# Eight-head transformer tower on one core: inverse sums spread through DRAM, queries of two heads in one matmul, and every add on GpSimd

## The chip, the cores and the metric

The kernel runs on one core of a Trainium2 chip. The metric is the device time of one execution in microseconds. Five engines take part: PE (TensorE, matmuls; its weight loads are listed as PEld), DVE (VectorE), ACT (ScalarE), POOL (GpSimd) and SP (SyncE, which here only issues DMAs). They run on their own and meet at semaphores.

## The reference

Images become 4 x 192 tokens of 64 numbers, with one class token ahead of each image: T = 193 positions. After a state-space layer, the part with most of the work is the product-key attention, for 8 heads:

```python
q = (x @ Wq).reshape(b, n, HEADS, DIM) * DIM ** (-0.5)
kv_scores, indices = _pk(x, Wq_pk, pk_keys)      # softmax over the 16 best of 64 x 64 sums
k = jnp.einsum('bnhk,bnhkd->bnhd', kv_scores, keys_table[ind])
v = jnp.einsum('bnhk,bnhkd->bnhd', kv_scores, values_table[ind])
sim = jnp.einsum('bihd,bjhd->bhij', q, k)        # then causal mask and softmax: attn
out = jnp.einsum('bhij,bjhd->bhid', attn, v)
return out.transpose(0, 2, 1, 3).reshape(b, n, HEADS * DIM) @ Wo
```

In `_pk` each token has 64 first and 64 second scores per head; a table entry (i, j) has the score first[i] + second[j], and the 16 best of the 4096 take part. A filter layer over 40 positions and a mixture of 8 experts follow.

## The kernel before

All numbers are float32. The 193 positions of four images are held flat, as FLAT = 769 columns (768 tokens and one class token that the images share), padded to WIDE = 770.

The kernel has three parts: a beginning up to about 67 us, the **head loop** up to about 517 us, and an end (filter and experts). The head loop runs over H = 8 heads and 2 * CH = 32 chunks of each. A chunk is 128 table entries: two of the 64 first scores by all 64 of the second. Instead of picking 16 entries, the kernel weighs all 4096: an entry whose score is below the token's cut gets the weight zero. Each chunk goes through these steps:

- `spread` (L390, SP) fetches two rows of scores from DRAM (`s1d`) and spreads them over 128 partitions, into one of NS = 8 slots of `sp_sb`. It is issued when the add of eight chunks before is done.
- The add, `d_sb` = `sp_sb` + first scores. In 28 chunks of a head it is one instruction on GpSimd (`add`, L523, instruction L528) that reads `s0r` in SBUF. In the four chunks with c % 8 == 1 (`on_vector`, L275) VectorE does it, in two instructions (L1034) that read the same scores in PSUM banks 2 and 3; they stand two chunks ahead of their use in VectorE's program. `d_sb` has ND = 4 slots; an add waits until the weighing of four chunks before is done (`w_ready`).
- `exps` (L727, ACT): the exponents, in two halves, L731, into PSUM.
- `weigh` (L1037, DVE): two instructions, L1041, which set to zero what is below the cut, into `w_sb` of NW = 4 slots.
- `gather` (L1379, PE): two matmuls with a table tile of keys and values as weights, L1387. They add up in banks 4 and 5 over the 32 chunks. In the trace each of these float32 matmuls has two records.

Between the chunks stand the steps of other heads, each engine in a fixed order that tables of chunk numbers set (lines 75 to 88). For the head before, `attend` (L1461 on PE, L720 on ACT, L1096 on DVE) runs the attention in two halves of two images, at chunks 0 to 15 and 16 to 31: `queries` (L1396), `key_scores` (L1403), `mask_scores` (L1058, four instructions on DVE), `prob_exps`, `values`, `turn_probs`, `output`, `to_residual`. For the next heads, `prepare` on DVE (L1102) finds the 16 best sums (`first_best`, `next_best`), and PE turns the first scores (`turn_first`, L1322). At the end of a head `normed_kv` (L1044) multiplies the gathered keys and values by the inverse of the sum of weights, `zb`, in three instructions (L1050, L1053, L1055); TensorE's first gather of the next head waits for it.

The **inverse sums** are made by `next_best` step 14 as `zinv`, tokens on partitions. `turn_z` (L1336) lays them along the columns and on all 128 partitions at once: matmuls of a broadcast column with the identity, three for each half and one for the class token (L1342, L1345), at chunks 1 and 6 (`Z_AT`). `z_out` (L664, ACT) copies bank 7 into `zb` at chunks 4 and 10.

The **queries** of one head are one matmul for each half (L1401), 64 rows by 386 columns, which ScalarE scales and copies into `q_sb` (L693). The last head's attention has no gathers around it and runs after the loop, step after step.

## Time and profile before

| | us |
|---|---|
| median of 3 runs | 610.18 (608.45 to 610.66) |
| the profiled execution | 611.75 |
| its span, first to last instruction | 610.0 |

| engine | busy, us | share of the span | instructions |
|---|---|---|---|
| PE | 559.0 | 92% | 2142 |
| DVE | 464.8 | 76% | 1596 |
| ACT | 382.5 | 63% | 875 |
| POOL | 398.5 | 65% | 317 |

"Busy" is the time in which at least one instruction of the engine ran. A group of instructions is given by its line, engine, operation, what it writes and reads, and its count; then its busy time, the mean duration of one in ns, and how long the engine was idle just before such instructions, with what ended most of that wait. The chain of work is followed back from the last instruction: at each step to what released it. A row in order of time has the start, the duration, what ran and how often, and in brackets the idle time before it and who ended it; neighbours of one line are merged into one row.

### The profile page before, as it was taken

The numbers are of one execution on the slowest core, as the hardware profiler recorded it, in microseconds if no ns is written. First come the engines' busy times: TensorE is split into PE (matmuls) and PEld (weight loads), VectorE is DVE, ScalarE is ACT, GpSimd is POOL, SyncE is SP. The second block draws the span as 40 slices with busy tenths as digits, with TensorE's granted clock in tenths as the row PEclk, the third lists the DMA queues.
The fourth block names the chain that finished last, engine by engine and source line by source line (L and its number), as shares of the span: only waits on it lengthen the run. The fifth ranks groups of instructions, "written<-read, shape, count | busy, mean of one in ns | idle before, by whom it ended". The sixth has DMA issues, their size and how long they took to land.

```text
span 610.0 us, 8520 instructions
## 1 busy us (share of the span) xinstructions
PE 559.0 (92%) x2142; PEld 327.4 (54%) x2142; DVE 464.8 (76%) x1596; ACT 382.5 (63%) x875; POOL 398.5 (65%) x317
## 2 busy tenths in 40 slices
PE   4689699999999999999999999999999999777695
PEld 3447365656466556555565655566555655633332
DVE  2356789989989999898899899998877786464411
ACT  3424576868686778777776867787776866420231
...
GB/s 221 1 2 89 283 246 259 308 303 242 281 253 265 266 267 263 255 264 263 280 245 272 254 268 258 269 263 251 277 274 279 202 219 9 79 1 1 0 0 13
DMA packets 48177, 122.62 MB, mean 201 GB/s; under 512 B 5504, under 2 KB 6176, under 8 KB 48000
## 3 DMA queue, kind: packets, MB, share of 16 engines
...
## 4 chain that ended last, share of the span: by engine, by line
PE 57%; DVE 25%; ACT 10%; issue 5%; POOL 2%; DMA 1%; DVEq 0%; ACTq 0%; POOLq 0%
PE ps L1387 33%; DVE rings L1041 11%; ACT ps L731 5%; PE ps L1502 3%; DVE rings L1034 2%; PE ps L1290 2%; DVE zbc L925 2%; PE ps L1401 1%; PE ps L1551 1%; ACT a L708 1%; PE ps L1534 1%; DVE zbc L353 1%; PE ps L1342 1%; PE ps L1416 1%; DVE a L1064 1%
## 5 line engine op out<-in xcount | busy, mean ns | idle before, releaser
L528 POOL TENSOR_TENSOR rings<-sp_sb,s0t 128x770 f32<-128x770 f32 x224 | 372.1, 1684 | 97.6 <-DVE rings L1041 71.7
L1387 PE MATMUL ps<-rings,tab_sb 128*128 128x384 f32 (+1 forms) x1024 | 364.8, 498 | 8.1 <-DVE rings L1041 4.2
L731 ACT ACTIVATE ps<-rings,eps_sb 128x384 f32<-128x384 f32 (+1 forms) x512 | 278.5, 576 | 109.3 <-DVE rings L1041 99.7
L1041 DVE SCALAR_TENSOR_TENSOR rings<-rings,ps 128x384 f32<-128x384 f32 (+1 forms) x512 | 260.1, 549 | 43.4 <-ACT ps L731 38.1
L1387 PEld LDWEIGHTS ps<-rings,tab_sb 128*128 128x128 f32 x1024 | 182.9, 190 | 140.7 <-DVE rings L1041 37.9
L1034 DVE TENSOR_TENSOR rings<-sp_sb,ps 128x384 f32<-128x384 f32 x64 | 32.2, 543 | 1.8 <-ACT s0t L657 1.8
L1502 PE MATMUL ps<-s0t 128*128 128x386 f32 x44 | 17.2, 543 | 3.2 <-ACT s0t L759 3.2
L772 ACT ACTIVATE sp_sb<-ps,bn 128x772 f32<-128x772 f32 x8 | 8.0, 995 | 19.4 <-PE ps L1534 12.0
L1186 DVE TENSOR_TENSOR sp_sb<-sp_sb 128x772 f32<-128x772 f32 x4 | 3.9, 963 | 20.1 <-ACT sp_sb L772 14.8
L925 DVE MATCH_REPLACE8 zbc<-zbc,kv 128x64 f32<-128x64 f32 x96 | 19.1, 207 | 0.0
L1290 PE MATMUL ps<-m_sb,x 64*128 64x256 f32 x48 | 18.0, 525 | 0.1
L921 DVE MAX8 zbc<-kv 128x8 f32<-128x64 f32 x96 | 15.8, 211 | 2.7 <-ACT kv L627 2.6
L353 DVE RECIPROCAL zbc<-zbc 64x386 f32<-64x386 f32 x4 | 10.2, 2558 | 8.0 <-ACT zbc L341 8.0
L1342 PEld LDWEIGHTS ps<-const_sb,zbc 128*128 128x128 f32 x96 | 13.7, 198 | 4.7 <-issue 0.9
L929 DVE MAX8 zbc<-zbc 128x8 f32<-128x64 f32 x98 | 16.0, 212 | 0.0
L1290 PEld LDWEIGHTS ps<-m_sb,x 64*128 64x128 f32 x48 | 11.5, 257 | 6.6 <-issue 4.0
L1502 PEld LDWEIGHTS ps<-s0t 128*128 128x128 f32 x44 | 8.9, 210 | 11.5 <-issue 7.4
L708 ACT ACTIVATE a<-a,amax 65x193 f32<-65x193 f32 x32 | 14.1, 441 | 0.0
L706 ACT ACTIVATE a<-a,amax 128x128 f32<-128x128 f32 x32 | 12.4, 387 | 2.6 <-DVE amax L1068 2.6
L1342 PE MATMUL ps<-const_sb,zbc 128*128 128x128 f32 x96 | 13.9, 282 | 0.0
L1062 DVE TENSOR_TENSOR a<-ps,const_sb 128x256 f32<-128x256 f32 x16 | 6.8, 422 | 9.3 <-PE ps L1416 9.2
L1401 PE MATMUL ps<-x2t,wqo_sb 64*64 64x386 f32 x32 | 13.5, 508 | 0.0
...
## 6 DMA issues: line engine op xcount, KB each, us to landing
sp_sb<-s1d SPq DMA_DIRECT2D x256, 385.0 KB, 4.3
...
s1d<-s0t SPq DMA_DIRECT2D x4, 385.0 KB, 4.8
...
out<-rest SPq DMA_DIRECT2D x2, 96.5 KB, 2.2
```

The lines of the kernel that those rows point to most:

```text
L353: link(nc.vector.reciprocal(lnw[:, 2, a:b], lnw[:, 2, a:b]))
L528: tt(d_sb[:, c % ND], sp_sb[:, c % NS], s0r[:, h % 2], ALU.add).then_inc(s.dp_ready, 1)
L708: last = nc.scalar.activation(a1[:, b], a1[:, b], ACT.Exp, bias=amax[0:T - TILE, 1, b:b + 1], accum_out=asum[0:T - TILE, 1, b:b + 1])
L731: nc.scalar.activation(ps[:, a, 0:hi - lo], d_sb[:, c % ND, lo:hi], ACT.Exp, bias=eps_sb[:, 2:3]).then_inc(s.e_ready, 1)
L925: last = nc.vector.match_replace(rest_sims[:, n, f], top[:, f, n, 0:8], lists[f], NEG)
L1034: last = nc.vector.tensor_tensor(d_sb[:, c % ND, lo:hi], sp_sb[:, c % NS, lo:hi], ps[:, 2 + a, 0:hi - lo], ALU.add)
L1041: nc.vector.scalar_tensor_tensor(w_sb[:, c % NW, lo:hi], d_sb[:, c % ND, lo:hi], 0.0, ps[:, a, 0:hi - lo], ALU.is_ge, ALU.mult).then_inc(s ...
L1290: last = mm(ps[:, bank, 256 * n:256 * n + 256].rearrange("p (k c) -> p k c", k=2), x2[:, lo:lo + TILE], m_sb[:].rearrange("d (k c) -> d k ...
L1342: last = mm(ps[:, 7, n * TILE:(n + 1) * TILE], zinv[:, 3 * half + n:3 * half + n + 1].broadcast_to([128, 128]), ident, start=True, stop=True)
L1387: last = mm(ps[:, 4 + a, 0:hi - lo], tab_sb[:, c // GRP, c % GRP], w_sb[:, c % NW, lo:hi], start=(c == 0), stop=(c == 2 * CH - 1))
L1401: mm(ps[0:D, q, 0:2 * T], wqo_sb[0:D, h], x2t[:, lo:hi], start=True, stop=True).then_inc(s.q_done, 1)
L1502: last = mm(ps[:, a, 0:2 * T], firw[:, k].rearrange("p s d -> p (s d)"), xpad[:, 2 * a:2 * a + 2, FAR - 2 * k:FAR - 2 * k + T], start=(k = ...
```

## The change

Three edits, made together:

1. **Inverse sums.** `turn_z` becomes one transpose of `zinv` at chunk 1: 7 rows (six tiles of tokens, one row that holds the class token) by 128 columns. ScalarE copies them to a small tile `zt` after chunk 3. SP stores `zt` to DRAM (`zd`), in two DMAs, ahead of chunk 13's spread, and, behind chunk 17's spread, spreads `zd` over 128 partitions into `zb`. `normed_kv` waits for that DMA.
2. **Queries.** For an even head one matmul with two heads' weights gives 128 rows: the head's own and the next head's. ScalarE copies both, to the two halves of a `q_sb` of double size. For an odd head nothing is done.
3. **Adds.** VectorE's adds go; GpSimd does all 32 of a head.

```diff
-EZ_AT, Z_AT, Z_OUT_AT, S0_AT, S0_OUT_AT = 20, (1, 6), (4, 10), (24, 25), (27, 28)
+EZ_AT, Z_AT, Z_OUT_AT, Z_STORE_AT, Z_LOAD_AT, S0_AT, S0_OUT_AT = 20, 1, 3, 12, 17, (24, 25), (27, 28)
...
+        zt = sb("zt", [NTILE + 1, 128])
+        zd = nc.dram_tensor("zd", (1, WIDE), F32, kind="Internal").ap()
...
-        q_sb = sb("q_sb", [D, NB, T])
+        q_sb = sb("q_sb", [D, 2, NB, T])
...
+            def store_z(h):
+
+                sp.wait_ge(s.z_out, h + 1)
+                if h:
+                    sp.wait_ge(s.z_in, 16 * h)
+                sp.dma_start(zd[:, 0:CLS].rearrange("a (n t) -> (a n) t", n=NTILE), zt[0:NTILE]).then_inc(s.z_stored, 16)
+                sp.dma_start(zd[:, CLS:FLAT], zt[NTILE:NTILE + 1, h:h + 1]).then_inc(s.z_stored, 16)
+
+            def spread_z(h):
+                sp.wait_ge(s.z_stored, 32 * (h + 1))
+                if h:
+                    sp.wait_ge(s.acc_read, 2 * h + 2)
+                sp.dma_start(zb[:, 0:FLAT], zd[:, 0:FLAT].broadcast_to([128, FLAT])).then_inc(s.z_in, 16)
...
             for h in range(H):
                 for c in range(2 * CH):
-                    if not on_vector(c):
-                        add(h, c)
+                    add(h, c)
...
-            def z_out(h, half):
-                act.wait_ge(s.z_done, 2 * h + half + 1)
-                n = 384 + half
-                nc.scalar.copy(zb[:, 384 * half:384 * half + n], ps[:, 7, 0:n]).then_inc(s.z_out, 1)
+            def z_out(h):
+                act.wait_ge(s.z_done, h + 1)
+                if h:
+                    act.wait_ge(s.z_stored, 32 * h)
+                nc.scalar.copy(zt[:], ps[0:NTILE + 1, 7, 0:128]).then_inc(s.z_out, 1)
...
             def queries_out(h, a, q=6):
-                act.wait_ge(s.q_done, 2 * h + a + 1)
-                nc.scalar.mul(q_sb[:, 2 * a:2 * a + 2].rearrange("p b t -> p (b t)"), ps[0:D, q, 0:2 * T],
-                              float(D) ** -0.5).then_inc(s.q_ready, 1)
+                if h % 2:
+                    return
+                act.wait_ge(s.q_done, h + a + 1)
+                for e in range(2):
+                    last = nc.scalar.mul(q_sb[:, e, 2 * a:2 * a + 2].rearrange("p b t -> p (b t)"), ps[e * D:(e + 1) * D, q, 0:2 * T],
+                                         float(D) ** -0.5)
+                last.then_inc(s.q_ready, 1)
...
-            def add(h, c):
-                dve.wait_ge(s.w_ready, 2 * (h * 2 * CH + c) + 2)
-                dve.wait_ge(s.s0_out, 2 * h + 2)
-                dve.wait_ge(sp_in[c % NS], 16 * (h * (2 * CH // NS) + c // NS + 1))
-                for a, (lo, hi) in enumerate(SPLIT):
-                    last = nc.vector.tensor_tensor(d_sb[:, c % ND, lo:hi], sp_sb[:, c % NS, lo:hi], ps[:, 2 + a, 0:hi - lo], ALU.add)
-                last.then_inc(s.dv_ready, 1)
-
...
-                dve.wait_ge(s.z_out, 2 * h + 2)
+                dve.wait_ge(s.z_in, 16 * (h + 1))
...
-            def turn_z(h, half):
-                if half == 0:
-                    pe.wait_ge(s.next_done, NEXT_STEPS * (h + 1))
+            def turn_z(h):
+
+                pe.wait_ge(s.next_done, NEXT_STEPS * (h + 1))
                 if h:
-                    pe.wait_ge(s.sc_ready if half else s.res_att, 2 * (h - 1) + 1)
-                for n in range(3):
-                    last = mm(ps[:, 7, n * TILE:(n + 1) * TILE], zinv[:, 3 * half + n:3 * half + n + 1].broadcast_to([128, 128]), ident,
-                              start=True, stop=True)
-                if half:
-                    last = mm(ps[:, 7, 384:385], zinv[0:H, NTILE:NTILE + 1].broadcast_to([H, 128]), ident[0:H, h:h + 1],
-                              start=True, stop=True)
-                last.then_inc(s.z_done, 1)
+                    pe.wait_ge(s.res_att, 2 * (h - 1) + 1)
+                nc.tensor.transpose(ps[0:NTILE + 1, 7, 0:128], zinv, ident).then_inc(s.z_done, 1)
...
+                if h % 2:
+                    return
                 lo, hi = HALF_T[a]
-                mm(ps[0:D, q, 0:2 * T], wqo_sb[0:D, h], x2t[:, lo:hi], start=True, stop=True).then_inc(s.q_done, 1)
+                mm(ps[:, q, 0:2 * T], wqo_sb[0:D, h:h + 2].rearrange("p h d -> p (h d)"), x2t[:, lo:hi], start=True, stop=True
+                   ).then_inc(s.q_done, 1)
```

TensorE, from the queries at the start of the second head on, in the kernel before (L1401 queries, L1387 gathers, L1342 inverse sums, L1413 and L1416 key scores):

```order
123 L1401 MATMUL ps<-x2t,wqo_sb 64x386
124 L1387 MATMUL ps<-rings,tab_sb 128x384
125 L1387 MATMUL ps<-rings,tab_sb 128x386
126 L1387 MATMUL ps<-rings,tab_sb 128x384
127 L1387 MATMUL ps<-rings,tab_sb 128x386
128 L1342 MATMUL ps<-const_sb,zbc 128x128 x3
129 L1387 MATMUL ps<-rings,tab_sb 128x384
130 L1387 MATMUL ps<-rings,tab_sb 128x386
131 L1387 MATMUL ps<-rings,tab_sb 128x384
132 L1387 MATMUL ps<-rings,tab_sb 128x386
133 L1413 MATMUL ps<-kvh,q_sb 128x128 x2
```

The same place in the changed kernel (L1398 queries, L1382 gathers, L1342 inverse sums, L1411 key scores):

```order
121 L1398 MATMUL ps<-x2t,wqo_sb 128x386
122 L1382 MATMUL ps<-rings,tab_sb 128x384
123 L1382 MATMUL ps<-rings,tab_sb 128x386
124 L1382 MATMUL ps<-rings,tab_sb 128x384
125 L1382 MATMUL ps<-rings,tab_sb 128x386
126 L1342 MATMUL ps<-const_sb,zbc 7x128
127 L1382 MATMUL ps<-rings,tab_sb 128x384
128 L1382 MATMUL ps<-rings,tab_sb 128x386
129 L1382 MATMUL ps<-rings,tab_sb 128x384
130 L1382 MATMUL ps<-rings,tab_sb 128x386
131 L1411 MATMUL ps<-kvh,q_sb 128x128 x2
```

The queries give 128 rows instead of 64, and the three matmuls of 128 rows are one of 7; the later block of four (L1342, L1345) is gone.

VectorE in the middle of a later head, before (L1041 weighing, L1034 its add, L1084 residual, the others of `prepare`):

```order
256 L1041 SCALAR_TENSOR_TENSOR rings<-rings,ps 128x384
257 L1041 SCALAR_TENSOR_TENSOR rings<-rings,ps 128x386
258 L987 SCALAR_TENSOR_TENSOR ps<-zbc,ps 128x6
259 L921 MAX zbc<-kv 128x8 x2
260 L1034 TENSOR_TENSOR rings<-sp_sb,ps 128x384
261 L1034 TENSOR_TENSOR rings<-sp_sb,ps 128x386
262 L1041 SCALAR_TENSOR_TENSOR rings<-rings,ps 128x384
263 L1041 SCALAR_TENSOR_TENSOR rings<-rings,ps 128x386
264 L1084 SCALAR_TENSOR_TENSOR rq<-ps,arec,rq 128x64
```

And in the changed kernel (L1049 weighing):

```order
244 L1049 SCALAR_TENSOR_TENSOR rings<-rings,ps 128x384
245 L1049 SCALAR_TENSOR_TENSOR rings<-rings,ps 128x386
246 L1003 SCALAR_TENSOR_TENSOR ps<-zbc,ps 128x6
247 L937 MAX zbc<-kv 128x8 x2
248 L1049 SCALAR_TENSOR_TENSOR rings<-rings,ps 128x384
249 L1049 SCALAR_TENSOR_TENSOR rings<-rings,ps 128x386
250 L1092 SCALAR_TENSOR_TENSOR rq<-ps,arec,rq 128x64
```

The two adds between the weighings are gone; nothing else moved on VectorE.

SP in the first head before, from the second part's store on (L388), with what each DMA waits for:

```order
13 L388 DMA s1d<-s0t 128x770 [waits unit_out]
14 L397 DMA sp_sb<-s1d 128x1x770 [waits dv_ready]
15 L397 DMA sp_sb<-s1d 128x1x770 [waits dp_ready] x7
16 L403 DMA tab_sb<-in_table 128x1x512 [waits w_used]
17 L397 DMA sp_sb<-s1d 128x1x770 [waits dv_ready]
```

And in the changed kernel (L383 that store, L392 spreads, L400 and L401 the sums' store, L407 their spread, L412 tables):

```order
12 L383 DMA s1d<-s0t 128x770 [waits unit_out]
13 L392 DMA sp_sb<-s1d 128x1x770 [waits dp_ready] x4
14 L400 DMA zd<-zt 6x128 [waits z_out]
15 L401 DMA zd<-zt 1x1
16 L392 DMA sp_sb<-s1d 128x1x770 [waits dp_ready] x4
17 L412 DMA tab_sb<-in_table 128x1x512 [waits w_used]
18 L392 DMA sp_sb<-s1d 128x1x770 [waits dp_ready]
19 L407 DMA zbc<-zd 128x769 [waits z_stored]
20 L392 DMA sp_sb<-s1d 128x1x770 [waits dp_ready] x3
```

Three DMAs stand among the spreads, two of them behind waits for ScalarE and for a store.

## Rows read from the trace of the kernel before

**Rows 1.** The page: engines' busy time, then groups by line (busy, mean ns | idle before).

```profile
PE 559.0 (92%) x2142; PEld 327.4 (54%) x2142; DVE 464.8 (76%) x1596; ACT 382.5 (63%) x875; POOL 398.5 (65%) x317
...
L528 POOL TENSOR_TENSOR rings<-sp_sb,s0t 128x770 f32<-128x770 f32 x224 | 372.1, 1684 | 97.6 <-DVE rings L1041 71.7
...
L731 ACT ACTIVATE ps<-rings,eps_sb 128x384 f32<-128x384 f32 (+1 forms) x512 | 278.5, 576 | 109.3 <-DVE rings L1041 99.7
L1041 DVE SCALAR_TENSOR_TENSOR rings<-rings,ps 128x384 f32<-128x384 f32 (+1 forms) x512 | 260.1, 549 | 43.4 <-ACT ps L731 38.1
...
L1034 DVE TENSOR_TENSOR rings<-sp_sb,ps 128x384 f32<-128x384 f32 x64 | 32.2, 543 | 1.8 <-ACT s0t L657 1.8
```

**Rows 2.** Line L1053: ns min/median/max, first and last start in us.

```profile
L1053 DVE TENSOR_TENSOR kvh<-ps,zbc x8: 542/544/558, 127.1 to 517.3; 128x384 f32<-128x384 f32 x8
```

**Rows 3.** Windows of a head: length, busy us (instructions) by engine, PEclk, DMA share, GB/s.

```profile
239.00:295.30 56.30, 55.30 (x224) 32.50 (x222) 51.64 (x186) 42.29 (x98) 46.49 (x29) 1.00 0.82 260
```

**Rows 4.** Waits from 150 to 500 us: total us, times, longest.

```profile
ACT ps L731 <- POOL rings L528: 7.0, 9, 1.3
```

**Rows 5.** The chain of work, 240 to 300 us: shares by line, then start, duration, what.

```profile
by line: PE ps L1387 35.0%; DVE rings L1041 20.4%; ACT ps L731 7.9%; issue 5.7%; DVE rings L1034 3.8%; DVE zbc L925 2.5%; PE ps L1342 2.2%; PE ps L1401 1.9%; DVE amax L1068 1.7%; DVE a L1064 1.6%; ACT a L708 1.5%; DVE a L1062 1.3%; DVE zbc 
...
242.91 0.67 PE ps L1342 x6
...
250.50 1.00 DVE rings L1034 x2
...
283.75 0.33 PE ps L1329 x3
...
295.47 0.79 PE ps L1401 x2
```

**Rows 6.** GpSimd in order of time: start, duration, instruction, count, wait before.

```profile
67.03 13.44 POOL L528 TENSOR_TENSOR rings<-sp_sb,s0t 128x770 f32<-128x770 f32 x8 [24.69 <-ACT s0t L657]
...
138.12 1.55 POOL L528 TENSOR_TENSOR rings<-sp_sb,s0t 128x770 f32<-128x770 f32 x1 [2.69 <-DVE rings L1041]
...
278.02 1.55 POOL L528 TENSOR_TENSOR rings<-sp_sb,s0t 128x770 f32<-128x770 f32 x1 [1.42 <-DVE rings L1041]
...
418.78 1.82 POOL L528 TENSOR_TENSOR rings<-sp_sb,s0t 128x770 f32<-128x770 f32 x1 [2.26 <-DVE rings L1041]
...
432.31 12.20 POOL L528 TENSOR_TENSOR rings<-sp_sb,s0t 128x770 f32<-128x770 f32 x7 [0.72 <-DVE rings L1041]
...
452.08 6.34 POOL L528 TENSOR_TENSOR rings<-sp_sb,s0t 128x770 f32<-128x770 f32 x4 [0.67 <-DVE rings L1041]
```

**Rows 7.** The chain of work in the first head.

```profile
77.18 1.10 PE ps L1342 x6
...
87.08 0.86 PE ps L1342 x6
87.94 0.31 PE ps L1345 x2
```

**Rows 8.** DMAs: KB each and landing in us; SP's waits from 150 to 500 us.

```profile
sp_sb<-s1d SPq DMA_DIRECT2D x256, 385.0 KB, 4.3
...
out<-rest SPq DMA_DIRECT2D x2, 96.5 KB, 2.2
...
DMA to landing us min/median/max: 3.2/4.3/6.9
...
SPq L397 <- POOL rings L528: 178.9, 165, 2.0
```

**Rows 9.** All engines in order of time, after the last gather.

```profile
517.73 0.15 DVE L1055 TENSOR_TENSOR kvh<-ps,zbc 128x4 f32<-128x4 f32 x1
...
518.59 0.71 PE L1413 MATMUL ps<-kvh,q_sb 64*128 64x128 f32 x4
```

**Rows 10.** VectorE's block of the mask in order of time, and the weighing behind it.

```profile
247.50 0.42 DVE L1062 TENSOR_TENSOR a<-ps,const_sb 128x256 f32<-128x256 f32 x1 [0.95 <-PE ps L1416]
...
249.22 1.01 DVE L1041 SCALAR_TENSOR_TENSOR rings<-rings,ps 128x384 f32<-128x384 f32 x2
```

More of the change, by code:

```diff
@@ L64 @@
 PITCH = 1024
-VEC_EVERY, VEC_AT = 8, 1
-VCH = 2 * CH // VEC_EVERY
-PCH = 2 * CH - VCH
 TOK_X, TOK_Z, TOK_H, TOK_U = range(4)
@@ L110 @@
 lnf_mean lnf_xc lnf_sq lnf_var lnf_std lnf_rinv x2_spread
-pk_m pk_mc xz_ready unit_done unit_out first_done next_done cut_es z_done z_out s0_done s0_out
+pk_m pk_mc xz_ready unit_done unit_out first_done next_done cut_es z_done z_out z_stored z_in s0_done s0_out
 s1_stored settled even_ready
-sp0 sp1 sp2 sp3 sp4 sp5 sp6 sp7 dp_ready dv_ready e_ready w_ready w_used acc0_done acc_read
+sp0 sp1 sp2 sp3 sp4 sp5 sp6 sp7 dp_ready e_ready w_ready w_used acc0_done acc_read
 tab0 tab1 tab2 tab3 tab4 tab5 tab6 tab7
@@ L273, in settle @@
             eng.sem_inc(s.settled, 1)
-        def on_vector(c):
-            return c % VEC_EVERY == VEC_AT
         def nth(h, c):
-            before = len([x for x in range(c + 1) if on_vector(x)])
-            return h * VCH + before if on_vector(c) else h * PCH + c + 1 - before
+            return h * 2 * CH + c + 1
         moew = part(s0t[:], [128, 5, E_ * D])
@@ L390, in spread @@
             def spread(h, c):
-                sp.wait_ge(s.dv_ready if on_vector(c) else s.dp_ready, nth(h, c))
+                sp.wait_ge(s.dp_ready, nth(h, c))
                 if c == 0 and h % 2 == 0:
@@ L415, in _ @@
                         next_table(h + 1, g - NTG // 2)
+                    if c == Z_STORE_AT:
+                        store_z(h)
+                    if c == Z_LOAD_AT:
+                        spread_z(h)
                     if h == 0 and c == NS:
@@ L517, in _ @@
             nc.gpsimd.memset(s1f[:, :, FLAT:WIDE], 0.0).then_inc(s.even_ready, 1)
-            pool.sem_inc(s.dp_ready, NS - NS // VEC_EVERY)
-            pool.sem_inc(s.dv_ready, NS // VEC_EVERY)
+            pool.sem_inc(s.dp_ready, NS)
             nc.gpsimd.memset(rq0[:], 0.0)
@@ L654, in first_out @@
                 if half == 0 and h > 1:
-                    act.wait_ge(s.dp_ready, NS - NS // VEC_EVERY + (h - 1) * PCH)
+                    act.wait_ge(s.dp_ready, NS + (h - 1) * 2 * CH)
                 lo, hi = SPLIT[half]
@@ L741, in _ @@
                         late_unit_out(FIRST_UNITS + (c - UNIT_OUT) // UNIT_EVERY)
+                    if c == Z_OUT_AT:
+                        z_out(h)
                     for half in range(2):
-                        if c == Z_OUT_AT[half]:
-                            z_out(h, half)
                         if c == S0_OUT_AT[half] and h < H - 1:
@@ L1003, in next_best @@
                     if h:
-                        dve.wait_ge(s.z_done, 2 * h)
+                        dve.wait_ge(s.z_done, h)
                     last = nc.vector.reciprocal(zinv[:, 0:nt], zsum[:, 0:nt])
@@ L1120, in _ @@
             dve.wait_ge(s.rq_zero, 1)
-            add(0, VEC_AT)
             for h in range(H):
                 for c in range(2 * CH):
-                    if on_vector(c + 2) and c + 2 < 2 * CH:
-                        add(h, c + 2)
-                    elif c + 2 == 2 * CH + VEC_AT and h < H - 1:
-                        add(h + 1, VEC_AT)
                     weigh(h, c)
@@ L1410, in key_scores @@
                     if h < H - 1:
-                        pe.wait_ge(s.z_out, 2 * h + 3)
+                        pe.wait_ge(s.z_out, h + 2)
                 for b in range(2):
-                    mm(ps[:, q, b * TILE:(b + 1) * TILE], q_sb[:, 2 * a + b, 0:TILE], kvh[0:D, 2 * a + b, 0:TILE],
+                    mm(ps[:, q, b * TILE:(b + 1) * TILE], q_sb[:, h % 2, 2 * a + b, 0:TILE], kvh[0:D, 2 * a + b, 0:TILE],
                        start=True, stop=True)
                 for b in range(2):
-                    last = mm(ps[0:n1, q + 1, b * T:(b + 1) * T], q_sb[:, 2 * a + b, TILE:T], kvh[0:D, 2 * a + b],
+                    last = mm(ps[0:n1, q + 1, b * T:(b + 1) * T], q_sb[:, h % 2, 2 * a + b, TILE:T], kvh[0:D, 2 * a + b],
                               start=True, stop=True)
@@ L1433, in turn_probs @@
                 pe.wait_ge(s.p_exp, 2 * h + a + 1)
-                if a == 0 and h < H - 1:
-                    pe.wait_ge(s.z_out, 2 * h + 4)
                 for b in range(2):
@@ L1478, in _ @@
                         late_unit(FIRST_UNITS + c // UNIT_EVERY)
+                    if c == Z_AT:
+                        turn_z(h)
                     for half in range(2):
-                        if c == Z_AT[half]:
-                            turn_z(h, half)
                         if c == S0_AT[half] and h < H - 1:
```

6 lines of the change are left out of this document (2 added, 4 removed).

## The prediction, made before the changed kernel was run

> **What bounds the kernel now.** I read the page's busy times first, then windows of one head's length, then the chain of work in order of time, and last GpSimd's instructions one after the other. The page [rows 1] gives TensorE 92% of the span, so the four other engines look like company. The kernel is a head loop: eight heads of 32 chunks, each chunk passing GpSimd or VectorE (add), ScalarE (exponent), VectorE (weighing) and TensorE (gather). The second half of VectorE's key and value scaling (L1053) runs once a head, at its end, from 127.1 to 517.3 us [rows 2]: seven intervals in 390.2 us, 55.74 us a head. A window of that length, 239.00 to 295.30 [rows 3], has TensorE busy 55.30 of 56.30 us at clock 1.00, VectorE 51.64 and GpSimd 46.49. Scaled to 55.74: TensorE 54.8, VectorE 51.1, GpSimd 46.0 us a head. So TensorE bounds it, VectorE is close behind (in the chain of 60 us of such work the gathers hold 35.0%, the weighing 20.4%, VectorE's adds 3.8% [rows 5]), and GpSimd has some 9 us a head to spare: ScalarE waited for it only 9 times in 350 us [rows 4].
>
> **All adds on GpSimd.** VectorE loses 64 instructions, 32.2 us in all [rows 1]; a pair of them takes 1.00 us [rows 5], so 4.0 us a head, of 51.1, which leaves 47.1. That pair stands in the chain itself. GpSimd gains four adds a head. An add costs 372.1/224 = 1.66 us by the page [rows 1]; unbroken stretches give 13.44/8 = 1.68, at the dear end 12.20/7 = 1.74, at the cheap end 6.34/4 = 1.59 [rows 6]. I take 1.68, the longest stretch, since the changed loop would be one long stretch: 32 adds are 53.8 us a head (50.9 to 55.8 by the ends). That is more than GpSimd has ever needed here, and it is the new bound.
>
> What the row shows of an add is 1.68 us for 770 columns. The Trainium skill's page "GPSIMD Engine Reference" counts about 2.6 cycles at 1.2 GHz for each element of such an add (section 3.1 Elementwise — side-by-side cycle accounting): an estimate by it is 1.67 us, and its section 4.1 Engine selection sends elementwise adds to VectorE, as GpSimd is called about 2 times slower. Here the pair on VectorE takes 1.00, so the factor is 1.7. With 2 in its place an add would be 2.0 us and a head 64 us. The sum goes by 1.68.
>
> **The inverse sums.** TensorE loses two blocks of three 128-column matmuls and a one-column one. In the chain a block of three (six records) is 0.67 us [rows 5], the small one 0.31 [rows 7]: 1.65 us a head. It gains one transpose, 0.33/3 = 0.11 us by the transposes of the first scores [rows 5]. Net 1.5 us a head. In head 0, where TensorE's clock is lower, the three are 1.10, 0.86 and 0.31 [rows 7]; less 0.2 for the transpose, 2.1 us. ScalarE loses two copies and gains a smaller one; it is never the bound. Three DMAs a head come to SP's queue: a store of six rows, a store of one element, a spread of 394 KB. The nearest rows for the landing are 2.2 us (a store to DRAM) and 4.3 us (a spread of 385 KB, at most 6.9) [rows 8]. Between store and spread SP has five chunks, 8.4 us, and between spread and use 15 chunks. Behind them on SP wait the spreads of chunks 13 and 18. These are issued eight adds ahead of use, 8 x 1.68 = 13.4 us, of which issue and landing take 0.5 + 4.3, so 8.6 us of cover. SP's store also waits for ScalarE's copy after chunk 3, while add 4 has just released SP: with GpSimd a full ring ahead, that is three chunks or 5 us, still covered. Cost nothing; if the cover were gone, the excess over 8.6 us would be paid once a head. SP waited 178.9 us for GpSimd in 350 [rows 8], so it has the time for three issues.
>
> **The queries.** Half of the matmuls go: 0.79 us for one (two records) [rows 5], two a head before, one on average now: 0.8 us a head. ScalarE's copies keep their number. In the tail, the last head's queries are already there. The last scaling ends at 517.73 + 0.15 = 517.88 and the key scores start at 518.59 [rows 9], held by the copy of the queries; without it about 0.1 us behind: 0.6 us gained, after the loop, where nothing covers it.
>
> **What is late next.** TensorE's need falls from 54.8 to 54.8 - 1.5 - 0.8 = 52.5 us, VectorE's to 47.1, GpSimd's rises to 53.8. All depends on whether GpSimd can run without a break. It waits now, 97.6 us in the run [rows 1], always for VectorE to free one of four slots. The longest wait, 2.26 to 2.69 us, is there once in each of the seven later heads; one of 1.42 follows later in five of them [rows 6]. The long one comes when VectorE reaches the mask of the scores and finds TensorE's key scores behind queued gathers. If GpSimd paces the loop, TensorE has no queue and this part should go. What stays is the block itself: from 247.50 to 249.22, 1.7 us [rows 10]. From the end of an add to the freed slot lie the exponents, 1.1, and the weighing, 1.0 us (two of 0.576 and 0.549 [rows 1], partly side by side). The ring gives three further adds, 5.0 us, so the cover is 2.9 us, and a 1.7 us block fits in. So I cost these waits at nothing, and name them as the first thing that can fail.
>
> **Sum.** Seven intervals x (55.74 - 53.8) = 13.6; head 0, still TensorE's own (60.1 us from the first add at 67.03 [rows 6] to 127.1, less 2.1, against 53.8 of adds), 2.1; tail 0.6. GpSimd enters head 1 up to a ring ahead, which is worth up to 2.9 us once; residual waits of 0.4 us a head would eat it, and I set one against the other. Together 16.3 us off. The profiled execution was 611.75 us (span 610.0 and 1.75 around it), 1.57 above the median of 610.18. It becomes 595.4, and the median 593.9; I say 594.
>
> **The rivals.**
> *GpSimd's waits survive (slower).* The ring is still four deep, and a paced GpSimd never makes up a wait. If w us of waits remain a head, the loop takes 7 x (53.8 + w); the gain is used up at w = 16.3/7 = 2.3. The long wait alone is 2.6, with the 1.42 4.0: 594 + 7 x 4.0 = 622. For it speaks that these waits come at fixed places of each head and belong to VectorE's program, which is not reordered; against it, that VectorE loses 4.0 us a head and the long wait is mostly TensorE's queue.
> *Dear adds (no change).* At 1.74 us, a head is 55.8, as now: only head 0 and the tail remain, 607.5. Waits of 1 to 2 us a head give the same. For it speaks that longer stretches are dearer than singles; against it, that they may contain waits too short to be shown.
> *Cheap adds.* At 1.59 GpSimd needs 50.9 and TensorE's 52.5 decides: 7 x 3.2 + 2.7 = 25.1 off, 585.
> *The spread of the sums is late.* The change would then trade matmuls for a wait of VectorE's scaling and of TensorE's first gather behind it. It takes over 15 chunks, 25 us, against 6.9 at most: hardly.
>
> **How the numbers follow.** GpSimd's pace without marked waits (589 to 600) 0.56; cheap adds (583 to 589) 0.07; dear adds or small waits, 600 to 607, 0.13, and 607 to 613, 0.12; waits of over 2.3 us 0.10; a late DMA 0.02. Leaving out 0.05 below 585 and the cases above 608 gives 585 to 608, about 0.8. A measurement of this kernel can tell 0.5%, 3 us, from no change; faster than 607.1 holds 0.76, within 0.12, slower 0.12.
>
> **What would show it.** Right: the adds stand in unbroken stretches, GpSimd busy over 95% of the loop, ScalarE's waits for it in the tens of us, TensorE waiting for VectorE's weighing; intervals of the scaling 53 to 55 us, the last pass 16 us earlier; key scores 0.1 us behind the last scaling. Wrong: a gap of over 1 us before an add in every head, an add away from 1.68, any wait of VectorE for the spread DMA, or head 0 not shortened.

## The result, and the profile after

The changed kernel takes 586.41 us (median of 4 runs, 584.88 to 586.62), against 609.91 of the kernel before measured beside it. The ratio is 0.9612 (95% interval 0.9588 to 0.9637): 23.5 us less, where 16 were forecast. The profiled execution took 584.88 us, with a span of 583.1.

The page of the changed kernel: engines, shares of the chain of work, and the groups that answer to [rows 1]. GpSimd's adds are now L540, the gathers L1382, the exponents L747, the weighing L1049.

```profile
PE 536.4 (92%) x2022; PEld 311.7 (53%) x2022; DVE 437.9 (75%) x1532; ACT 379.1 (65%) x867; POOL 446.4 (77%) x349
...
PE 77%; DVE 12%; ACT 4%; issue 2%; POOL 2%; DMA 1%; DVEq 0%; ACTq 0%; POOLq 0%
...
L540 POOL TENSOR_TENSOR rings<-sp_sb,s0t 128x770 f32<-128x770 f32 x256 | 420.5, 1726 | 23.2 <-ACT s0t L668 21.8
...
L747 ACT ACTIVATE ps<-rings,eps_sb 128x384 f32<-128x384 f32 (+1 forms) x512 | 278.5, 576 | 84.9 <-DVE rings L1049 78.9
L1049 DVE SCALAR_TENSOR_TENSOR rings<-rings,ps 128x384 f32<-128x384 f32 (+1 forms) x512 | 260.5, 550 | 51.9 <-ACT ps L747 44.6
```

GpSimd waited 97.6 us before its adds; now it is 23.2, of which 21.8 are the one wait before the loop. In order of time its 256 adds are five rows:

```profile
63.57 13.14 POOL L540 TENSOR_TENSOR rings<-sp_sb,s0t 128x770 f32<-128x770 f32 x8 [21.80 <-ACT s0t L668]
76.86 18.56 POOL L540 TENSOR_TENSOR rings<-sp_sb,s0t 128x770 f32<-128x770 f32 x11 [0.15 <-DVE rings L1049]
95.60 37.66 POOL L540 TENSOR_TENSOR rings<-sp_sb,s0t 128x770 f32<-128x770 f32 x23 [0.17 <-DVE rings L1049]
133.60 4.89 POOL L540 TENSOR_TENSOR rings<-sp_sb,s0t 128x770 f32<-128x770 f32 x3 [0.34 <-DVE rings L1049]
138.93 346.55 POOL L540 TENSOR_TENSOR rings<-sp_sb,s0t 128x770 f32<-128x770 f32 x211 [0.43 <-DVE rings L1049]
```

The last 211 adds stand in one stretch, 346.55/211 = 1.642 us each. All the waits of [rows 6], the one of 2.6 us in each head too, are gone.

The second half of the scaling (now L1061) answers to [rows 2], and windows of two heads, one with queries and one without, to [rows 3]:

```profile
L1061 DVE TENSOR_TENSOR kvh<-ps,zbc x8: 557/558/559, 123.1 to 490.1; 128x384 f32<-128x384 f32 x8
```

```profile
176.20:228.10 51.90, 51.74 (x206) 30.36 (x206) 48.09 (x176) 40.66 (x94) 51.90 (x33) 1.00 0.89 294
228.10:281.20 53.10, 53.09 (x209) 31.05 (x209) 48.09 (x176) 42.07 (x98) 53.10 (x33) 1.00 0.90 285
```

A head takes (490.1 - 123.1)/7 = 52.43 us, in turn 53.1 (in it TensorE makes the queries of two heads) and 51.9. TensorE and GpSimd both are busy all the time; VectorE has 48.1 us of work and is idle for 3.8 and 5.0 us of these two heads (4.7 us in the window of [rows 3]).

Of the 26.9 us between the two spans, 7 x (55.74 - 52.43) = 23.2 lie in the seven later heads, 0.5 in the first, and 3.5 ahead of the loop (the first add at 63.57 instead of 67.03). The last is no effect of the change: the profile of the kernel with the queries alone, below, has most of it too (64.16), with a median no shorter. The end gives 0.3 back.

### The profile page after: what moved, and what is told of

Read it like the earlier page. It is cut to its first block, busy times and chain, and to the rows that moved or that the text cites. A ratio compares the mean times of both kernels' runs of the same rounds, so it can differ in the third digit from the quotient of the medians.

```text
span 583.1 us, 8276 instructions
## 1 busy us (share of the span) xinstructions
PE 536.4 (92%) x2022; PEld 311.7 (53%) x2022; DVE 437.9 (75%) x1532; ACT 379.1 (65%) x867; POOL 446.4 (77%) x349
## 4 chain that ended last, share of the span: by engine, by line
PE 77%; DVE 12%; ACT 4%; issue 2%; POOL 2%; DMA 1%; DVEq 0%; ACTq 0%; POOLq 0%
PE ps L1382 52%; DVE rings L1049 4%; PE ps L1498 3%; PE ps L1293 2%; PE ps L1414 1%; PE ps L1411 1%; PE ps L1530 1%; PE ps L1547 1%; DVE zbc L348 1%; ACT ps L747 1%; PE ps L1422 1%; PE ps L1398 1%; PE ps L1443 1%; PE ps L1330 1%; PE ps L310 1%
## 5 line engine op out<-in xcount | busy, mean ns | idle before, releaser
L540 POOL TENSOR_TENSOR rings<-sp_sb,s0t 128x770 f32<-128x770 f32 x256 | 420.5, 1726 | 23.2 <-ACT s0t L668 21.8
L1382 PE MATMUL ps<-rings,tab_sb 128*128 128x384 f32 (+1 forms) x1024 | 362.0, 499 | 3.1 <-issue 2.5
L747 ACT ACTIVATE ps<-rings,eps_sb 128x384 f32<-128x384 f32 (+1 forms) x512 | 278.5, 576 | 84.9 <-DVE rings L1049 78.9
L1049 DVE SCALAR_TENSOR_TENSOR rings<-rings,ps 128x384 f32<-128x384 f32 (+1 forms) x512 | 260.5, 550 | 51.9 <-ACT ps L747 44.6
L1382 PEld LDWEIGHTS ps<-rings,tab_sb 128*128 128x128 f32 x1024 | 184.1, 191 | 138.4 <-DVE rings L1049 34.0
L1293 PE MATMUL ps<-m_sb,x 64*128 64x256 f32 x48 | 16.3, 482 | 0.0
L333 ACT ACTIVATE zbc<-zbc 64x386 f32<-64x386 f32 x4 | 2.1, 526 | 17.5 <-DVE zbc L342 17.5
L1411 PEld LDWEIGHTS ps<-kvh,q_sb 64*128 64x128 f32 x64 | 8.3, 186 | 9.1 <-issue 9.1
L1414 PE MATMUL ps<-kvh,q_sb 64*65 64x193 f32 x64 | 13.0, 323 | 0.0
L1422 PEld LDWEIGHTS ps<-wqo_sb,kvh 64*128 64x128 f32 x64 | 8.3, 186 | 8.9 <-issue 7.7
L817 DVE BATCH_NORM_STATS2 kv<-ps 128x6 f32<-128x64 f32 (+1 forms) x8 | 1.7, 257 | 14.6 <-PE ps L1211 8.5
```

Source lines behind the costliest of these rows:

```text
L540: tt(d_sb[:, c % ND], sp_sb[:, c % NS], s0r[:, h % 2], ALU.add).then_inc(s.dp_ready, 1)
L747: nc.scalar.activation(ps[:, a, 0:hi - lo], d_sb[:, c % ND, lo:hi], ACT.Exp, bias=eps_sb[:, 2:3]).then_inc(s.e_ready, 1)
L1049: nc.vector.scalar_tensor_tensor(w_sb[:, c % NW, lo:hi], d_sb[:, c % ND, lo:hi], 0.0, ps[:, a, 0:hi - lo], ALU.is_ge, ALU.mult).then_inc(s ...
L1293: last = mm(ps[:, bank, 256 * n:256 * n + 256].rearrange("p (k c) -> p k c", k=2), x2[:, lo:lo + TILE], m_sb[:].rearrange("d (k c) -> d k ...
L1382: last = mm(ps[:, 4 + a, 0:hi - lo], tab_sb[:, c // GRP, c % GRP], w_sb[:, c % NW, lo:hi], start=(c == 0), stop=(c == 2 * CH - 1))
L1411: mm(ps[:, q, b * TILE:(b + 1) * TILE], q_sb[:, h % 2, 2 * a + b, 0:TILE], kvh[0:D, 2 * a + b, 0:TILE], start=True, stop=True)
```

## The experiments

Twelve kernels were run. For each stand the median and the mean length of the seven later heads, from the first and last start of the scaling's second half in its profile. The second number is the finer one: runs of one kernel differ by 2 us and more, mostly outside the loop.

| kernel | median, us | a head, us |
|---|---|---|
| before | 609.9 | 55.74 |
| adds alone | 597.7 | 54.24 |
| inverse sums alone | 604.2 | 54.81 |
| queries alone | 610.6 | 55.85 |
| sums and queries | 603.3 | 54.91 |
| all three (the changed kernel) | 586.4 | 52.43 |
| the same, two of 32 adds back on VectorE | 591.3 | 53.27 |
| the same, shorter adds | 585.4 | 52.44 |
| the same, fewer key scores | 583.9 | 52.34 |
| the same, both | 582.0 | 52.32 |
| the same, less sorting | 584.6 | 52.39 |
| the same, fewer key scores and less sorting | 584.2 | 52.35 |
| the same, all three less | 579.9 | 52.27 |
| the same, exponents in SBUF | 842.7 | 84.0 |

### One part alone

**Adds alone.** In the kernel before:

```diff
-                    if not on_vector(c):
-                        add(h, c)
+                    add(h, c)
```

and VectorE's `add` and its counters go.

> All adds on GpSimd, inverse sums and queries as before. My theory: the changed kernel's 52.43 us a head is where GpSimd's 32 adds (32 x 1.643 = 52.6 us) and TensorE's work meet. With only this edit TensorE still needs 54.8 us a head, so a head goes from 55.74 to about 54.8, 7 x 0.9 = 6.6 us off: 603. GpSimd waits for VectorE again, some 2 us a head. Rival (VectorE's adds stood in the chain, so their whole 4.0 us a head counts): limited by 52.6, 588. Rival (a full GpSimd and its waits cost): 612 or more.

Measured: 597.68 us, ratio 0.9816 (0.9786 to 0.9847), 54.24 us a head. It lies between the first theory and its rival, and met neither. A window of one head:

```profile
234.13:288.52 54.39, 54.39 (x223) 32.87 (x224) 48.21 (x176) 41.89 (x98) 52.45 (x33) 1.00 0.84 267
```

TensorE is busy in the whole window. So its need with all its old work is at most 54.4 us a head (54.8 by the forecast's scaling of busy time), and in the kernel before at least 1.3 us of a head were not TensorE's but VectorE's, with its adds. "At most", since a busy engine may still wait inside its records, as the fewer key scores below show. Of GpSimd's 73 us of waits in the loop 11.3 are left. This edit alone is worth 12.2 us.

**Inverse sums alone** (VectorE keeps its adds):

```diff
+                    if c == Z_AT:
+                        turn_z(h)
                     for half in range(2):
-                        if c == Z_AT[half]:
-                            turn_z(h, half)
```

with the store and the spread on SP as in the changed kernel.

> Only the inverse sums go by transpose and DMA; queries as before, VectorE keeps its four adds a head. My theory: TensorE loses 1.5 us a head, and VectorE's part of the chain hides some of it: 7 x 1.0 to 1.5 off, 599 to 603. Rival (this edit carries most of the gain of 23.5 us, since it also takes a wait of TensorE for the mask, ahead of the second half, out): 592 or less.

Measured: 604.20 us, ratio 0.9916 (0.9892 to 0.9939), 54.81 a head: 0.9 of the 1.5 us that TensorE loses, a little less than the 1.0 at the low end of the forecast, and the time lies 1.2 us above its range. The rival did not come.

**Queries alone:**

```diff
+                if h % 2:
+                    return
                 lo, hi = HALF_T[a]
-                mm(ps[0:D, q, 0:2 * T], wqo_sb[0:D, h], x2t[:, lo:hi], start=True, stop=True).then_inc(s.q_done, 1)
+                mm(ps[:, q, 0:2 * T], wqo_sb[0:D, h:h + 2].rearrange("p h d -> p (h d)"), x2t[:, lo:hi], start=True, stop=True
+                   ).then_inc(s.q_done, 1)
```

> Only the queries of two heads by one matmul. My theory: 0.8 us a head at most and a little in the tail, 604 to 607. Rival (a burst of twice as many copies on ScalarE in every other head holds the exponents up by as much): 609 to 611.

Measured: 610.60 us, ratio 1.0009 (0.9989 to 1.0029): nothing. The rival's case. Heads take in turn 56.7 and 55.7 us, where all took 56.1 before: what a head without queries saves, a head with queries for two pays. That it pays by ScalarE's copies was not tested in this kernel. One chain fits it: in the run with all three engines lighter, below, these copies (`q_sb`) hold 2.1% of the chain over a head with queries, 1.1 us of 54, and such a head is 1.1 us longer than its neighbour (52.87 and 51.77). (These are single intervals; the last two heads of every kernel are shorter, having less sorting.)

**Sums and queries**, the changed kernel with the adds as before:

```diff
+        def on_vector(c):
+            return c % VEC_EVERY == VEC_AT
...
-                    add(h, c)
+                    if not on_vector(c):
+                        add(h, c)
```

> Both TensorE edits, VectorE keeps its four adds a head (the changed kernel with the third edit undone). My theory: TensorE's need falls to 52.5 us a head, but VectorE's 51.1 us of work and the pieces of the chain that stand on it hold it: 594 to 600, so the adds' move is worth 8 to 14 of the 23.5 us although alone it is worth 6. Rival (TensorE alone paces): 587, and the move of the adds is worth nothing beside the two others.

Measured: 603.28 us, ratio 0.9903 (0.9874 to 0.9933), slower than both cases had it. One head of it, and how GpSimd waits in it:

```profile
236.70:292.50 55.80, 54.02 (x209) 30.69 (x209) 51.51 (x186) 42.38 (x99) 46.28 (x29) 1.00 0.84 269
```

```profile
247.12 1.55 POOL L555 TENSOR_TENSOR rings<-sp_sb,s0t 128x770 f32<-128x770 f32 x1 [2.10 <-DVE rings L1073]
...
274.90 1.55 POOL L555 TENSOR_TENSOR rings<-sp_sb,s0t 128x770 f32<-128x770 f32 x1 [1.92 <-DVE rings L1073]
```

TensorE is idle for 1.8 us a head, and the long waits of GpSimd are there. So the two TensorE edits do not remove these waits, and without the adds' move they are worth 6.6 us; with it 597.7 - 586.4 = 11.3. The adds are worth 12.2 alone and 603.3 - 586.4 = 16.9 with the two others. The parts, 12.2 + 6.6 = 18.8, do not add up to 23.5: each takes away what bounds once the other is gone.

### Which engine paces the changed kernel

The forecast had named GpSimd.

**Shorter adds.** For heads 1 to 7:

```diff
-                tt(d_sb[:, c % ND], sp_sb[:, c % NS], s0r[:, h % 2], ALU.add).then_inc(s.dp_ready, 1)
+                n_ = 706 if h else WIDE
+                tt(d_sb[:, c % ND, 0:n_], sp_sb[:, c % NS, 0:n_], s0r[:, h % 2, 0:n_], ALU.add).then_inc(s.dp_ready, 1)
```

> The changed kernel, with GpSimd's adds of heads 1 to 7 over 706 of 770 columns (the last 64 columns keep what stood there, so part of the result is left out). Nothing else changes. My theory: GpSimd paces the changed kernel (32 x 1.64 = 52.6 us a head, 52.43 measured), and TensorE needs 54.24 (the kernel with the adds alone, TensorE without a break) - 1.54 - 0.79 = 51.9. With adds of about 1.51 us TensorE paces: 7 x 0.5 = 3.7 us off, 582 to 584. Rival (TensorE paces already, GpSimd merely keeps up): 586 to 587, as before. Rival (any faster add goes straight through): 7 x 4.2 = 29 off, 557.

Measured: 585.43 us, ratio 0.9599 (0.9579 to 0.9619). The heads take 53.1, 51.94, 53.11, 51.95, 53.12, 51.54, 52.30 us; in the changed kernel it was 53.09, 51.93, 53.10, 51.92, 53.11, 51.54, 52.31. They agree to 0.02 us, while GpSimd has its waits back. Its adds (ns: least, median, most), and then its waits from 140 to 470 us (in all, times, longest):

```profile
L541 POOL TENSOR_TENSOR rings<-sp_sb,s0t x256: 1424/1628/1855, 63.8 to 483.0; 128x706 f32<-128x706 f32 x112, 128x770 f32<-128x770 f32 x16
```

```profile
POOL rings L541 <- DVE rings L1050: 20.6, 36, 0.9
```

So GpSimd, though busy all the time, does not pace the changed kernel. The first theory fell, and the third with it. The median lies between the ranges of the first two, 1.0 us below the changed kernel's, while the heads have not moved.

**Fewer key scores:**

```diff
-                for b in range(2):
+                for b in range(1 if 0 < h < H - 1 else 2):
                     mm(ps[:, q, b * TILE:(b + 1) * TILE], q_sb[:, h % 2, 2 * a + b, 0:TILE], kvh[0:D, 2 * a + b, 0:TILE],
                        start=True, stop=True)
-                for b in range(2):
+                for b in range(1 if 0 < h < H - 1 else 2):
```

> The changed kernel, with the key scores of heads 1 to 6 computed for one image of each half only (the others keep old numbers): TensorE loses 1.3 us in each of six heads, GpSimd, VectorE and ScalarE do the same work. My theory (GpSimd paces): 585 to 587, no change. Rival (TensorE paces): 6 x 1.3 = 7.8 off, 578.6.

Measured: 583.88 us, ratio 0.9567 (0.9549 to 0.9584), 52.34 a head: 0.1 us a head less, where 1.1 was TensorE's share. Neither case met the median; the heads are those of the first. What changes is the chain of work, here over one head of the changed kernel and the same stretch of this one:

```profile
by line: PE ps L1382 79.3%; PE ps L1414 2.4%; PE ps L1411 2.4%; PE ps L1422 2.2%; PE ps L1398 1.6%; PE ps L1443 1.4%; PE ps L1330 1.2%; DVE rings L1049 1.2%; ACT ps L747 1.1%; issue 0.9%; PE ps L1447 0.9%; PE ps L1425 0.9%; PE ps L1446 0.9%
```

```profile
by line: DVE rings L1049 27.6%; PE ps L1382 24.7%; ACT ps L747 12.9%; issue 7.0%; POOL rings L540 6.2%; ACT q_sb L708 2.1%; ACT a L724 1.6%; DVE zbc L937 1.6%; PE ps L1330 1.2%; ACT a L722 1.1%; PE ps L1422 1.1%; DVE amax L1076 1.0%; DVE zb
```

In the changed kernel nearly the whole chain is TensorE; take 1.3 us from it and weighing and exponents take its place, at the same length. TensorE's busy time fell from 536.4 to 534.0 us in all, 0.4 us for each of the six heads and not 1.3, so its records must hold waits too. This run alone does not clear GpSimd, whose last 211 adds stand in one stretch again, of 346.67 us; the next one does. Weighing and exponents pass one PSUM buffer for each half to and fro: the next exponents wait until the weighing has read the last ones.

**Both:** the two edits together.

> Both of the two edits above, shorter adds and fewer key scores. My theory: only with both does the time fall by more than 4 us, since two engines stand level: TensorE's need is 50.6 us in six heads, so 7 x 0.5 + 6 x 1.3 = 11.3 off, 575, or up to 578 if VectorE's part of the chain shows. Rival (only one of the two engines counts): the same time as the one of the two runs above that is faster.

Measured: 581.95 us, ratio 0.9556 (0.9532 to 0.9580), 52.32 a head: as with fewer key scores alone, though GpSimd waits here as often as with shorter adds alone. The 11 us did not come.

**Two adds back on VectorE**, chunks 1 and 17:

```diff
+VEC_EVERY, VEC_AT = 16, 1
```

and the code of the four adds, as above.

> The changed kernel with two of 32 adds a head (chunks 1 and 17) back on VectorE. GpSimd's need falls to 30 x 1.64 = 49.3 us, VectorE's rises by 2.0 to about 49. My theory: between the changed kernel and four adds on VectorE (603.3): VectorE's adds stand in the chain, so the 0.5 us a head that TensorE would give is eaten: 586 to 593. Rival (GpSimd's pace is all that matters): 583.

Measured: 591.29 us, ratio 0.9703 (0.9686 to 0.9720), 53.27 a head. VectorE's 2.0 us more make a head 0.84 us longer, although GpSimd has 3.3 us less to do; only the last head hardly pays (0.25 us). VectorE's adds do stand in the chain.

**Less sorting:**

```diff
+                lists = lists[0:1] if h > 1 and what else lists
...
-                    for f in range(2):
+                    for f in range(len(lists)):
```

in the second and the third pass of `first_best`.

> The changed kernel; for heads 2 to 7 VectorE sorts only one of the two score lists in its second and third pass (24 of 48 operations a head left out, about 2.6 us of VectorE a head in six heads). GpSimd and TensorE do the same work. The theory now: the two runs before this one moved a head by at most 0.1 us (53.1 and 51.9 in turn), so neither GpSimd's pace nor TensorE's work alone sets it; the loop of ScalarE's exponents and VectorE's weighing, which share one PSUM buffer for each half, is level with TensorE. Less VectorE work alone then leaves TensorE: 584 to 587. Rival (the VectorE and ScalarE loop alone paces): 6 x 2 = 12 off, 574.

Measured: 584.61 us, ratio 0.9582 (0.9548 to 0.9616), 52.39 a head: nothing, as for a level TensorE. VectorE's busy time fell by 1.5 us a head (46.6 in place of 48.1), with 18 records fewer, so the 2.6 us and the 24 operations of the expectation were too high; by 1.5 us the rival's 12 us off become some 9, which did not come either.

**All three less:**

> Shorter adds, fewer key scores and less sorting together. Theory of three level engines and a level loop: now every one of them is lighter, and the time falls below that of the shorter adds with fewer key scores (582) by 1 to 1.3 us a head: 572 to 576. Rival (something else paces, such as the DMA or the order of the steps): 580 to 582.

Measured: 579.92 us, ratio 0.9513 (0.9472 to 0.9554). The median met neither case, and the profile speaks against the first: a head takes 52.27 us, 0.16 less than in the changed kernel, so the loop gives 1.1 of the 6.5 us. The rest lies outside the seven later heads, where no work was taken away. The profiled execution (582.25) was the slowest of this kernel's four; of the 2.6 us that it is below the changed kernel's profiled one, 1.9 are at the end, where the filter's 44 matmul records take 536 ns on average and not 566. The two fastest executions (578.7), at a clock of 0.941 in place of 0.930, have no profile. The chain from 229 to 283 us, shares and some of its pieces:

```profile
by line: DVE rings L1051 27.2%; PE ps L1384 25.6%; ACT ps L748 16.0%; issue 7.6%; ACT q_sb L709 2.1%; DVE amax L1078 2.0%; DVE a L1074 1.8%; ACT a L725 1.6%; DVE zbc L939 1.6%; DVE a L1072 1.2%; PE ps L1332 1.2%; ACT a L723 1.1%; PE ps L142
...
244.13 1.02 DVE rings L1051 x2
245.47 1.02 DVE rings L1051 x2
...
264.15 2.90 PE ps L1384 x8
...
274.93 2.65 PE ps L1384 x8
```

Up to 264 us, two thirds of the head, it goes by VectorE and ScalarE, a chunk in no less than about 1.34 us; from there to the end of the head by TensorE. The 1.34 us are the round of one half's buffer: 0.576 for the exponents, 0.550 for the weighing, 0.2 for handing over. VectorE's small pieces of sorting fit beside it. In the changed kernel, and then in this run with half of the sorting, the weighings start at the same distance:

```profile
259.54 1.02 DVE L1049 SCALAR_TENSOR_TENSOR rings<-rings,ps 128x384 f32<-128x384 f32 x2
260.48 0.09 DVE L941 MATCH_VALUE_LOAD zbc<-zbc,kv 128x8 f32 x1
260.55 0.21 DVE L941 MATCH_REPLACE8 zbc<-zbc,kv 128x64 f32<-128x64 f32 x1
260.68 0.08 DVE L941 MATCH_VALUE_LOAD zbc<-zbc,kv 128x8 f32 x1
260.74 0.21 DVE L941 MATCH_REPLACE8 zbc<-zbc,kv 128x64 f32<-128x64 f32 x1
260.88 1.02 DVE L1049 SCALAR_TENSOR_TENSOR rings<-rings,ps 128x384 f32<-128x384 f32 x2
```

```profile
259.57 1.02 DVE L1051 SCALAR_TENSOR_TENSOR rings<-rings,ps 128x384 f32<-128x384 f32 x2
260.51 0.08 DVE L943 MATCH_VALUE_LOAD zbc<-zbc,kv 128x8 f32 x1
260.58 0.21 DVE L943 MATCH_REPLACE8 zbc<-zbc,kv 128x64 f32<-128x64 f32 x1
260.91 1.02 DVE L1051 SCALAR_TENSOR_TENSOR rings<-rings,ps 128x384 f32<-128x384 f32 x2
```

The bare rounds, 32 x 1.34 = 42.9 us, are less than a head. The rest are places where another head's step stands in the round, such as the mask (2.65 us from one weighing to the next) or ScalarE's exponents of the attention (2.0). The weighings of chunks 1 to 22 take 34.8 us in both kernels, to 0.1 us, so this part of a head is not TensorE's or GpSimd's in the changed kernel either, though its chain reads as TensorE's. The sorting that was left out lies in chunks 17 to 29: a third beside rounds that it does not lengthen, the rest where TensorE decides. The key scores lie in the first part, where TensorE does not. That is why taking work from one engine, or from all three, hardly moves a head. That no kernel took work from ScalarE, or from TensorE in the last third of a head, leaves this account a reading of the chains and not a test.

**GpSimd at full length, the two others less:**

> Fewer key scores and less sorting, GpSimd's adds at full length. Theory: GpSimd then paces at 32 x 1.64 = 52.5 us a head, so heads of 53.1 can fall but the mean (52.43) can not: 582 to 586, up to 10 above the run with all three. Rival (GpSimd is not near the pace, since it waited for almost nothing only because its adds stretch): the same time as with all three lighter.

Measured: 584.19 us, ratio 0.9569 (0.9525 to 0.9613), 52.35 a head, 0.1 more than with all three. Its chain over a head, by line:

```profile
by line: DVE rings L1050 30.4%; ACT ps L747 21.5%; POOL rings L540 19.4%; issue 9.0%; ACT a L724 3.3%; ACT a L722 2.6%; DVE amax L1077 2.0%; DVE a L1073 1.8%; DVE zbc L938 1.6%; ACT q_sb L708 1.3%; DVE a L1071 1.2%; DVE zbc L990 1.0%; DVE z
```

GpSimd's adds hold 19.4% of it (6.2% in the run with fewer key scores), and 211 adds stand in a stretch of 346.55 us, to the hundredth that of the changed kernel. So here GpSimd does come into the chain, after having used up its lead: its own need is 32 x 1.642 = 52.55 us, a tenth above the heads of 52.43. In the changed kernel the lead just lasts for seven heads. With more heads, or an add that costs 0.1 us more (3.2 us a head), it would pace, by this estimate.

### Loosening the loop of ScalarE and VectorE

```diff
+        e_sb = sb("e_sb", [128, 2, WIDE])
...
-                    act.wait_ge(s.w_ready, 2 * (h * 2 * CH + c) + a + 2 * ND - 1)
-                    nc.scalar.activation(ps[:, a, 0:hi - lo], d_sb[:, c % ND, lo:hi], ACT.Exp,
+                    act.wait_ge(s.w_ready, 2 * (h * 2 * CH + c) + a + 2 * ND - 3)
+                    nc.scalar.activation(e_sb[:, c % 2, lo:hi], d_sb[:, c % ND, lo:hi], ACT.Exp,
```

> The changed kernel, with ScalarE's exponents written to two slots in SBUF instead of one PSUM buffer, so that ScalarE may be a chunk ahead of VectorE. Theory: the loop of exponents and weighing comes loose, TensorE's need and GpSimd's pace stay: 581 to 586. Rival: VectorE's weighing now reads two operands from SBUF, and the Trainium skill's page SBUF - State Buffer (Who interferes with whom) says that such an instruction contends with a GpSimd instruction that reads SBUF, one blocking the other; then adds and weighings, 1.64 and 1.0 us a chunk, would stand one behind the other at 2.6 us a chunk and a head would take over 80 us: over 780.

Measured: 842.68 us, ratio 1.3817 (1.3772 to 1.3863), 84.0 us a head. Instructions of the weighing and of the adds (ns: least, median, most), and some in order of time:

```profile
L1050 DVE SCALAR_TENSOR_TENSOR rings<-rings,e_sb x512: 510/551/2178, 69.5 to 745.0; 128x384 f32<-128x384 f32 x86, 128x386 f32<-128x386 f32 x85
L541 POOL TENSOR_TENSOR rings<-sp_sb,s0t x256: 1546/1812/2815, 66.9 to 740.2; 128x770 f32<-128x770 f32 x128
```

```profile
300.20 1.82 POOL L541 TENSOR_TENSOR rings<-sp_sb,s0t 128x770 f32<-128x770 f32 x1 [1.03 <-DVE rings L1050]
...
300.37 2.54 DVE L1050 SCALAR_TENSOR_TENSOR rings<-rings,e_sb 128x384 f32<-128x384 f32 x2
...
303.05 1.55 POOL L541 TENSOR_TENSOR rings<-sp_sb,s0t 128x770 f32<-128x770 f32 x1 [1.03 <-DVE rings L1050]
```

A pair of weighings that starts 0.17 us behind an add takes 2.54 us instead of 1.02: it ends only after the add. Add and weighing no longer overlap, 1.6 + 1.0 us a chunk, 32 times: 83 to 84 us a head. By the Trainium skill's page "SBUF — State Buffer" (Who interferes with whom), a VectorE instruction with two SBUF inputs contends with a GpSimd instruction that reads SBUF, and the later of the two blocks; the trace agrees, at 842.7 us. ScalarE, whose writes moved to SBUF as well, takes 1.12 us for a pair of exponents in place of 1.09, so its part is not what costs. That the weighing has its exponents in PSUM is thus what lets GpSimd's adds run beside it. Whether the kernel gains when the loop of ScalarE and VectorE is loosened stays open: that this loop paces is read from the chains above, and no run changed it alone.

## Why the prediction was right, and where it was not

The time, 586.4, lies in the range, near its low end; the forecast value was 7.6 us above. That it lies in the range is in part luck. The case on which the sum stands, GpSimd's pace (589 to 600), does not hold it; it fell in the edge below, where TensorE was to decide. Two of the signs named for being right are missing too: intervals of 53 to 55 us (52.43 came), and waits of ScalarE for GpSimd in the tens of us. From 150 to 500 us they are:

```profile
ACT ps L747 <- POOL rings L540: 3.8, 8, 1.1
```

By the prediction's own steps:

- **GpSimd runs without breaks.** Right. Its waits in the loop fell from some 73 us to 1.4, and the long ones at the mask are gone; the cover of 2.9 us against a block of 1.7 held. The run with TensorE's edits alone shows that it is the adds' move that takes most of them away, not TensorE's lighter load; the adds alone leave 11.3 us, which the lighter load then removes. (The 97.6 us were not "always for VectorE": 24.7 of them are the one wait for ScalarE before the loop [rows 6].)
- **An add is 1.68 us, a head 53.8.** The mis-sized term. An add is 1.642 us in the long stretch. The mean over all adds before, 1.66 [rows 1], was nearer than the stretch of eight that was chosen. By it GpSimd's need is 52.55 us.
- **GpSimd is the new bound.** Wrong, by a hair: 8% shorter adds move no head by more than 0.02 us. What was named as late next, "TensorE's need ... 52.5 us", is what a head takes (52.43), and the chain of work is TensorE's to 77%. But TensorE is not alone either: with 1.3 us of its work and 8% of the adds gone, a head is 0.1 us shorter. By the chains what holds it then is the loop of exponents and weighing, with the steps that stand in it, over two thirds of a head. The prediction's account of VectorE as 47.1 us of work (48.1 measured) missed this, since what counts is a chunk's way through both engines and back, not one engine's busy time. The rival "cheap adds" (585, from adds of 1.59 and TensorE as the bound) had the time, with a chance of 0.07, though not the price of an add.
- **The chances.** The range was given about 0.8; by the parts listed beside it, it holds 0.02 + 0.56 + 0.13 and some 0.02 of the next, about 0.75 with the late DMA.
- **The sums.** TensorE's 1.5 us a head was right in size. Store and spread were hidden, as costed: SP waited 4.5 us in all for ScalarE's copy, the spread landed in 5.9 us, and VectorE waits for no DMA. The waits of SP's queue, and the page's row of the spread:

```profile
SPq L400 <- ACT zt L679: 4.5, 4, 2.7
```

```profile
zbc<-zd SPq DMA_DIRECT2D x8, 384.5 KB, 5.9
```

- **The queries, 0.8 us a head.** Alone they gave nothing. With the rest, heads with queries take 53.1 us and those without 51.9; their own share of the 11.3 us was not measured.
- **Head 0, 2.1 us.** It came to 0.5. The matmuls went, but TensorE's first gathers took longer. The chain of the changed kernel:

```profile
66.84 2.90 PE ps L1382 x4
...
74.83 3.17 PE ps L1382 x8
```

In the kernel before, the same pieces took 2.05 and 2.59 us, together 1.4 less. The windows over them (TensorE's busy time, then the granted clock) of the changed kernel, and of the kernel before:

```profile
66.50:70.50 4.00, 3.66 (x6) 0.50 0.95 283
...
74.50:78.50 4.00, 4.00 (x13) 0.83 0.48 143
```

```profile
66.00:70.00 4.00, 1.80 (x8) 0.78 0.20 79
...
78.00:82.00 4.00, 4.00 (x16) 1.00 0.84 264
```

The changed kernel's loop began with TensorE at the lower level, 1.2 GHz, and stayed there into the window from 74.5 us on; the one before began it at 0.78 on average. Neither the change nor the earlier start forces that. The run with shorter adds and fewer key scores starts its loop as early (63.12 us) and does the same work in head 0, but it has TensorE at the upper level, 2.4 GHz, from 70.5 us on, and its head 0 took 57.2 us, 2.9 less than before:

```profile
66.50:70.50 4.00, 4.00 (x9) 0.65 1.00 322
70.50:74.50 4.00, 4.00 (x14) 1.00 0.73 240
```

So the 2.1 us are covered, in the changed kernel's profile, by some 2.4 us at the lower clock. What set the moment at which it rose is open.
- **The tail, 0.6 us.** The key scores start 0.15 us behind the last scaling, instead of 0.71 [rows 9]:

```profile
490.59 0.15 DVE L1063 TENSOR_TENSOR kvh<-ps,zbc 128x4 f32<-128x4 f32 x1
...
490.89 0.68 PE ps L1411 x4
```

The gain is still there 14 us later and is lost in the filter, whose 44 matmul records take 566 ns on average, 543 before; over all the runs, which do not touch the filter, this average lies between 536 and 574, so the loss is no effect of the change. From the last scaling to the end it is 93.0 us, 92.7 before.
- **GpSimd's waits survive**, the rival on the slower side: did not come. It priced waits of 4.0 us a head; the kernel with sums and queries alone still has such waits, so it was a fair rival, and the adds' move is what removed most of its cause.
